# Casting the expert weights through SBUF in 128 pieces instead of DRAM to DRAM in 32

**Profile.** The page is one execution under the profiler, slowest core; times in us unless marked ns, Lnnn a source line. Parts: engine busy times, 40 slices in busy tenths (PEclk is TensorE's granted clock), DMA queues, the critical chain, the costliest instruction groups (busy, mean ns, idle before and its releaser), DMA issues.

```text
span 3801.1 us, 52366 instructions; the slowest of 8 cores (3759.2 to 3801.1 us)
## 1 busy us (share of the span) xinstructions
PE 2431.2 (64%) x17734; PEld 1373.7 (36%) x17734; DVE 1399.6 (37%) x2400; ACT 942.4 (25%) x1656; POOL 1127.4 (30%) x1095
## 2 busy tenths in 40 slices
PE   1657877788666646661017996697688877888400
PEld 0323333234444434441012443343355544555200
DVE  2231641112223323235872243355233323333467
ACT  0221101112333323330111233211234333444100
POOL 1000000102444434446640000000344434444576
PEclk9767777779888888886559997798899989999755
DMA  9988979996788776678950110020687777666799
GB/s 178 112 96 98 102 79 116 117 113 188 272 272 273 261 210 217 206 238 262 309 198 1 24 39 27 23 45 12 180 276 262 266 236 225 221 219 233 244 317 332
DMA packets 209611, 674.60 MB, mean 177 GB/s; under 512 B 64939, under 2 KB 65515, under 8 KB 188240
## 3 DMA queue, kind: packets, MB, share of 16 engines
q0 software_dynamic: 144672, 445.13, 52.6%
q1 hardware_dynamic: 64688, 226.11, 16.3%
HBM read 858.40 MB, written 284.16 MB: 301 GB/s over the span
## 4 chain that ended last, share of the span: by engine, by line
PE 44%; DMA 29%; issue 11%; DVE 8%; POOL 4%; ACT 3%; another core or an unknown queue 0%; DVEq 0%; ACTq 0%; SPq 0%; POOLq 0%
PE p L470 41%; DMA arena<-wbf,widx 19%; DMA arena<-y_dram,sidx 4%; DMA arena<-sw 3%; PE p L484 3%; DVE x_sb L959 3%; POOL arena L422 2%; DVE st L794 2%; POOL arena L445 2%; ACT arena L726 1%; DMA u_dram<-arena 1%; DMA sb_sb<-sb 1%; POOL arena L434 1%; DVE arena L926 1%; ACT uT L694 1%
## 5 line engine op out<-in xcount | busy, mean ns | idle before, releaser
L470 PE MATMUL p<-arena 128*128 128x128 bf16 (+5 forms) x10392 | 1427.9, 295 | 655.1 <-DMA arena<-wbf,widx 276.4
L470 PEld LDWEIGHTS p<-arena 128*128 128x128 bf16 (+2 forms) x10392 | 801.9, 104 | 1264.8 <-issue 992.6
L950 DVE COPY arena<-p 128x512 f32<-128x512 f32 x764 | 494.7, 686 | 1040.3 <-PE p L470 1039.8
L484 PE MATMUL p<-cbf_sb,arena 128*128 128x128 bf16 x3440 | 305.0, 240 | 450.5 <-DVE arena L818 383.3
L422 POOL DMA_INDIRECT arena<-u_dram,tidx x382 | 381.9, 1000 | 622.5 <-PE p L484 535.7
L470 PE MATMUL p<-uT,arena 128*128 128x512 bf16 x2048 | 522.7, 416 | 2.7 <-ACT arena L711 2.7
L434 POOL DMA_INDIRECT arena<-wbf,widx x382 | 378.5, 991 | 473.9 <-PE p L470 162.3
L726 ACT ACTIVATE arena<-p,b1sel 128x128 bf16<-128x128 f32 x764 | 240.5, 366 | 942.1 <-PE p L470 907.4
L941 DVE SCALAR_TENSOR_TENSOR x_sb<-p,x_sb 128x512 f32<-128x512 f32 x256 | 176.5, 691 | 779.5 <-PE p L470 779.0
L484 PEld LDWEIGHTS p<-cbf_sb,arena 128*128 128x128 bf16 x3440 | 244.7, 108 | 465.9 <-issue 465.7
L718 ACT COPY arena<-p 128x1024 bf16<-128x1024 bf16 x382 | 387.3, 1014 | 79.2 <-PE p L484 78.6
(11 more groups left out here) (102 smaller groups left out, 677.4 us busy)
## 6 DMA issues: line engine op xcount, KB each, us to landing
y_dram<-arena SPq DMA_DIRECT2D x382, 512.0 KB
wbf<-w POOLq DMA_DIRECT2D x32, 2048.0 KB, 96.8
arena<-sw POOLq DMA_DIRECT2D x32, 1024.0 KB, 14.5
x_sb<-x SPq DMA_DIRECT2D x4, 2048.0 KB, 45.6
u_dram<-arena SPq DMA_DIRECT2D x32, 256.0 KB, 2.1
out<-x_sb SPq DMA_DIRECT2D x16, 512.0 KB, 7.8
arena<-u_dram,tidx POOLq DMA_INDIRECT x382
arena<-wbf,widx POOLq DMA_INDIRECT x382
```

What stands on the lines that cost most here:

```text
L470: return e.matmul(out=out, lhsT=lhsT, rhs=rhs, start=start, stop=stop, skip_group_check=True)
L484: ins = e.transpose(out=dst[:, dk * 128:dk * 128 + 128], in_=src[:, dk * n:dk * n + n], identity=idn)
L950: e.tensor_copy(out=yt[n % 3][:, dc * 512:dc * 512 + 512], in_=p01[:, dc * 512:dc * 512 + 512]).then_inc(dve_y, 1)
```

**Old kernel.**

- median of 3 runs: 3769.71 us (3764.21 to 3872.95)
- the profiled execution, its own time: 3802.63 us
- its span, slowest core (3): 3801.1 us
- spans of the cores: 3759.2 to 3801.1 us
- TensorE busy in the span: 2431.2 us (64%)
- VectorE, GpSimd, ScalarE busy: 1399.6, 1127.4, 942.4 us
- first cast issued: 60.9 us
- last cast issued, first weight gather issued: 723, 872.7 us

**Reference program.**

```python
probs = jax.nn.softmax(xf @ router_w + router_b, axis=-1)
tw, ti = jax.lax.top_k(probs, K)                  # 8 of 64 experts for each token
...
h = jax.nn.silu(xf @ W1 + B1) @ W2 + B2           # W1 1024x256, W2 256x1024, float32
cw = jnp.sum(jnp.where(ti == e, tw, 0.0), axis=-1)
acc + cw[:, None] * h
...
x = x + 0.5 * ffn(layernorm(x))
x = x + attention(layernorm(x))
x = x + 0.5 * ffn(layernorm(x))
```

**Patch.** A cast now covers one expert's half (128 rows of 2048 elements, 512 KB of bf16). It goes DRAM to SBUF, into one of four half buffers in two of the three weight buffers, and a second DMA from SBUF stores it to `wbf`. GpSimd issues both: the store of piece i-2 behind the cast of piece i, after a wait for cast i-2; the cast waits for the store of piece i-4. 36 pieces are issued ahead instead of 9 casts, the rest at the same places, four for one; `CASTED` issues the last two stores. The routing tables `Bm` and `Am` move out of that buffer, onto the room of earlier routing tables, so `INV` waits for the transposes of `WSEL`; and one memset of 8192 bytes per partition goes and one shrinks.

```diff
-CASTS_AFTER = {5: 2, 7: 6, 9: 2, 11: 6, 13: 2, 15: 5}
+CASTS_AFTER = {5: 8, 7: 24, 9: 8, 11: 24, 13: 8, 15: 20}
+NCAST = 2 * E
...
+        if f == 0:
+            plan.append(("CASTED",))
...
-    plan.extend(casts[:9])
-    del casts[:9]
+    plan.extend(casts[:36])
+    del casts[:36]
...
-    Bm = [view(640 * i, 256, F16) for i in range(16)]
-    Am = [view(640 * i + 256, 384, F16) for i in range(16)]
+    Bm = [view(XGO + 640 * i, 256, F16) for i in range(16)]
+    Am = [view(XGO + 640 * i + 256, 384, F16) for i in range(16)]
...
-    d_cast, d_u = sem("d_cast"), [sem(f"d_u{i}") for i in range(3)]
+    d_cast, d_wbf = ([sem(f"d_{n}{i}") for i in range(4)] for n in ("cast", "wbf"))
+    d_u = [sem(f"d_u{i}") for i in range(3)]
...
+    def half(i):
+        return ws[i // 2 % 2 * 2][:, i % 2 * 2048:i % 2 * 2048 + 2048]
...
-                elif k == "CAST":
-                    r, h = (it[1] // 2) * 512, it[1] % 2
-                    e.dma_start(out=wbf[r:r + 512, h * 2048:h * 2048 + 2048],
-                                in_=(w2_in if h else w1_in)[r:r + 512, :]).then_inc(d_cast, 16)
+                elif k == "CAST" or k == "CASTED":
+                    i = it[1] if k == "CAST" else NCAST
+                    if k == "CAST":
+                        if i >= 4:
+                            e.wait_ge(d_wbf[i % 4], 16 * (i // 4))
+                        e.dma_start(out=half(i), in_=(w2_in if i % 2 else w1_in)[i // 2 * 128:i // 2 * 128 + 128, :]).then_inc(d_cast[i % 4], 16)
+                    for b in ((i - 2,) if k == "CAST" else (i - 2, i - 1)):
+                        if b >= 0:
+                            e.wait_ge(d_cast[b % 4], 16 * (b // 4 + 1))
+                            e.dma_start(out=wbf[b // 2 * 128:b // 2 * 128 + 128, b % 2 * 2048:b % 2 * 2048 + 2048],
+                                        in_=half(b)).then_inc(d_wbf[b % 4], 16)
...
-                        e.wait_ge(d_cast, 16 * 32)
+                        for i in range(4):
+                            e.wait_ge(d_wbf[i], 16 * (NCAST // 4))
...
-                    e.memset(view(0, 14336), 0.0).then_inc(dve_ms, 1)
+                    e.memset(view(XGO, 6144), 0.0).then_inc(dve_ms, 1)
                     e.memset(view(SMO, 8192), 0.0).then_inc(dve_ms, 1)
-                    e.memset(view(SWO + 32768, 8192), 0.0).then_inc(dve_ms, 1)
...
                 elif k == "INV":
+                    if t == 0:
+                        e.wait_ge(pe_tr, tr["WSEL", f])
```

More of the change, by code:

```diff
@@ L79, in make_plan @@
     plan = []
-    casts = [("CAST", i) for i in range(32)]
+    casts = [("CAST", i) for i in range(NCAST)]
     def unit(u):
@@ L415, in _ @@
                         e.wait_ge(dve_tidx, f + 1)
-                        e.wait_ge(dve_ms, 4)
+                        e.wait_ge(dve_ms, 3)
                         for i in range(3):
```

**After the run.** Change in run time: +1.7%.

The changed kernel took 3859.31 us (median of 5 runs, 3820.75 to 3920.71) against 3774.5 us before (5 runs, 3764.21 to 3872.95). The ratio is 1.0166, with a 95% interval of 1.0097 to 1.0235: slower, by 37 to 89 us; whether by more than 2% stays open. The profiled execution took 3859.31 us, its span on the slowest core (1) is 3857.8 us.

The account below looks back on a forecast made before the run. It took the DMA engines as full in the stage of the casts, with two waits on the path: 15 us from sw, 15 from layer norm and 5 from smaller memsets, 35 us saved, gave 3735 us, range 3680 to 3810.

Parts of the forecast that it names:

- TensorE's shared experts run as long as the casts, so most of that is not on the path: Stage of the casts: a transfer gain up to 100 us or loss of 30 was mostly off the path.
- 15 us from sw: TensorE's 80.5 us wait for sw loads queued behind casts: a shorter queue was to save 15 us net.
- eight pieces of 5 us ahead of an sw load: GpSimd's blocking in each piece delays the next sw load's issue, returning most of the first gain on sw.
- the four stores cost 5.7 us: Stores from SBUF to `wbf` replacing one 2 MB cast: 5.7 us at SyncE's 365 GB/s.
- up to 15.4 us for four: Four casts into SBUF: at most 15.4 us, from the 7.7 us shortest landing of 1 MB sw loads.
- the 21 us that the prediction called an upper bound: Four casts plus four stores for 2 MB: at most 21 us, against about 20 us for one cast before.
- lower estimate of 17 us: The same four casts and stores, with an estimated 2 us of each landing occupying no engine: 17 us.
- A shallow queue shortens both: A queue of two casts shortens TensorE's wait for sw and layer norm's: 15 us taken from each.
- layer norm and the memsets together were to give 20: Layer norm's stores landing sooner than 21.6 us were to give 15 us, smaller memsets 5 us.
- The strongest other side: Pieces of 7 us, by GpSimd's two waits or core contention, give 3890 us; slower by over 2% had chance 0.18.

**Why the prediction was wrong.**

The forecast was 3735 us, faster by 35 us, in a range of 3680 to 3810 us. Measured were 3859.31 us, ratio 1.0166 (1.0097 to 1.0235).

The main cause: casting through SBUF, with GpSimd issuing the cast and the store of each piece, slowed the queue that also brings the shared experts' weights (sw), and TensorE waited for these. The stage moved 152 MB through DMA engines that were already full (GpSimd's queue alone filled 92% of them), where it had moved 85. In the median of the cores TensorE's wait for sw rose from 102 to 147 us, and its first matmul of a routed tile came at 879 us instead of 853, although 28 us of waiting for layer norm had gone. With the pieces cast DRAM to DRAM, and all else as changed, that wait was 102 us, the first routed matmul came at 832 us, and the kernel was faster than before, 0.9926 (0.9868 to 0.9984). With the stores left out, and zeros gathered in place of the weights, the wait was 29 us, the first routed matmul came at 744 us, and the kernel took 3655.97 us. The traffic to HBM is the same with the stores as before (858.40 MB read, 284.16 MB written); what they add is the passage of 67 MB through the engines once more.

The added pass alone is not shown to make the kernel slower than before. With the stores moved to SyncE's queue, and GpSimd waiting for one thing in each piece instead of two, the kernel took 0.9966 of the time before (0.9904 to 1.0028). The first weight gather, which marks the end of the casts, came at 849 us there, between 815 us with DRAM to DRAM pieces and the 872 and 889 us of two profiles of the changed kernel. So of the 57 to 74 us lost at the gather, 34 stay with the pass through SBUF, and 23 to 40 went with the issue by GpSimd. The stage's bytes moved at 193 GB/s instead of 187 and 184, which gives the same 22 and 39 us. Which part of that issue it was, the two waits, the sw loads behind them, the single queue or the two casts ahead, was not taken apart and stays open.

**The step that failed: "TensorE's shared experts run as long as the casts, so most of that is not on the path".** The shared experts run that long because their weights come through the same queue: with the stores left out the first routed matmul, which follows them, came at 744 us instead of 879. Their fifth pair of loads was issued 36 us later (678 instead of 642 us in the median), and on core 1 they ended at 862.9 us instead of 839.4. The prediction's 15 us from sw had the wrong sign: the wait grew by 45 us. It did say that GpSimd blocks in each piece, but it reckoned with eight pieces of 5 us ahead of an sw load. Two of the blocks have 24 pieces: the one ahead of the fifth pair took 145 us, against 118 for the same stretch before and 128 with DRAM to DRAM pieces, where the wait did not grow.

**The term that was mis-sized: "the four stores cost 5.7 us".** It took the 365 GB/s of SyncE's transfers over the whole kernel, 222 of whose 226 MB lie outside this stage. Adding a 512 KB store to a cast added 2.4 us, so four add about 10 us, counting what the casts lose beside them. The casts into SBUF were forecast at up to 15.4 us for four and took 12.3 (4 x 3.1); that they stayed under it is luck, since the figure came from the shortest of the sw loads. Together 22 us for 2 MB, over the 21 us that the prediction called an upper bound and far over its lower estimate of 17 us, against 19 us (4 x 4.8) DRAM to DRAM. SyncE's own stores show how little a rate carries from one stage to another. In the stage of the casts, before and then after (packets, MB, share):

```profile
q1 hardware_dynamic: 2306, 4.20, 5.2%
q1 hardware_dynamic: 2308, 4.21, 2.0%
```

By the prediction's own arithmetic these are 99 GB/s over 813 us and 261 GB/s over 805 us, and neither is 365.

**"A shallow queue shortens both" waits: half right.** For layer norm it held, and by more than forecast. Its stores landed in 10.7 us instead of 21.6; VectorE began it 7 us earlier on core 1 (53.0 instead of 59.8 us), by the smaller memsets. TensorE's wait for its output fell from 131 to 103 us in the median, 28 us, where layer norm and the memsets together were to give 20. For sw it failed: 45 us more instead of 15 less.

**The strongest other side** (7 us a piece, TensorE idle for sw, 3890 us) named the right mechanism, with GpSimd's waits and a contended transfer, at a piece that is too long: 5.4 to 6.1 us were measured.

The Trainium skill, on the page "DMA: Bandwidth & Descriptors", section Specifications, gives about 358 GB/s of HBM bandwidth for a core. An estimate by that page: a piece's 1.57 MB of HBM traffic (1.05 read, 0.52 written) takes 4.4 us on either way. The traces agree for DRAM to DRAM, where three times 110 GB/s is 330 GB/s of HBM traffic, and for the casts alone, where twice 170 GB/s is 340 GB/s read. Through SBUF the traffic was 1.57 MB in 5.5 us, 286 GB/s, so there HBM's bandwidth by itself doesn't explain the time.

**What to carry to other kernels.**

Here a detour through SBUF that left HBM traffic as it was cost the DMA engines every byte again (152 MB instead of 85). Where they are full, price the added pass by a run of that stage with the pass left out, not by a rate from a quieter one. Loads that wait their turn behind such work, in one engine's program and one queue, put its cost on the path, even if the work itself has slack: look at what else comes through the queue. Moving the stores to another engine's queue, with one wait less in each piece, took back 23 to 40 us at the end of the stage. Small pieces and early placement, with the smaller memsets, were worth something by themselves: without the way through SBUF the kernel was faster than before (0.9926).

**What the runs showed that was not expected.**

A cast from DRAM into SBUF ran at about 170 GB/s of bf16, the same cast DRAM to DRAM at 106 to 110 GB/s: the target alone is worth 1.7 us in 4.8. That gain is real, but a 512 KB store from SBUF beside the casts costs 2.4 us and takes more than all of it back. Issued from SyncE's queue the same store cost 2.2 to 2.4 us, hardly less, and yet the kernel was back at the time before (0.9966).
